# Returning the rows of a mixture-of-experts FFN by scatter as each group of slots is done

## The edit

The normalised rows and the rows in `XS` become 129 words long, and the last word holds the token's number. At the start all slots of two arrays `XS` (one for each FFN) are filled with zero rows whose number points behind the tokens, so that slots without a token can be sent back too. There is no `YS`: when a group's rows are back in `XG`, GpSimd scatters them tile by tile into `BACK`, at the row that the number names. The spill groups move to the head of the order; their computation is still skipped when expert 0 has few tokens, while their loads (issued last) and their 13 scatters (issued first) are made in any case. When all 37 scatters have landed, four direct loads bring `BACK` to `XN` in token order.

```diff
-EGROUPS = [(e, TOKENS + (e - 1) * CAP, [P, P, EREST]) for e in range(1, EXPERTS)] + [(0, 0, [P] * _first)]
-MAIN = len(EGROUPS)
-EGROUPS += [(0, P * t, [P] * min(4, TILES - t)) for t in range(_first, TILES, 4)]
-TAIL = len(EGROUPS) - MAIN
-ALWAYS = EGROUPS[MAIN][1]
+EGROUPS = [(0, P * t, [P] * min(4, TILES - t)) for t in range(_first, TILES, 4)]
+TAIL = len(EGROUPS)
+ALWAYS = EGROUPS[0][1]
+EGROUPS += [(e, TOKENS + (e - 1) * CAP, [P, P, EREST]) for e in range(1, EXPERTS)] + [(0, 0, [P] * _first)]
+ROW = D + 1
+FILL_A = 20
+FILL_B = SLOTS // P - FILL_A
...
-        XN = sb("XN", [P, TILES, D])
+        XNI = sb("XNI", [P, TILES, ROW])
+        XN = XNI[:, :, 0:D]
...
+        XGI = arena[:, 0:GTILES * ROW].rearrange("p (j d) -> p j d", d=ROW)
+        XG = XGI[:, :, 0:D]
+        TOKEN = arena[:, 0:GTILES * ROW].bitcast(I32).rearrange("p (j d) -> p j d", d=ROW)
...
-        XS = dram("XS", [SLOTS, D])
-        YS = dram("YS", [SLOTS, D])
+        XS = [dram(f"XS{f}", [SLOTS, ROW]) for f in range(2)]
+        BACK = dram("BACK", [TOKENS + SLOTS, D])
...
+            for f in range(2):
+                a, b = FILL_A * P, (FILL_A + FILL_B) * P
+                sp.dma_start(XS[f][0:a, :].rearrange("(p j) d -> p (j d)", p=P), fill_a).then_inc(slots_zeroed, 16)
+                sp.dma_start(XS[f][a:b, :].rearrange("(p j) d -> p (j d)", p=P), fill_b[:, 0:FILL_B * ROW]
+                             ).then_inc(slots_zeroed, 16)
+                sp.dma_start(XS[f][b:SLOTS, :], fill_b[0:SLOTS - b, FILL_B * ROW:]).then_inc(slots_zeroed, 16)
 
             def ffn_io(f):
 
                 sp.wait_ge(scattered, 16 * TILES * (f + 1))
-
-                def load(g):
+                for g in [*range(TAIL, len(EGROUPS)), *range(TAIL)]:
                     e, s0, rows = EGROUPS[g]
                     j, full = ETILE[g], sum(r == P for r in rows)
-                    sp.dma_start(XG[:, j:j + full, :], XS[s0:s0 + full * P, :].rearrange("(j p) d -> p j d", p=P)
+                    sp.dma_start(XGI[:, j:j + full, :], XS[f][s0:s0 + full * P, :].rearrange("(j p) d -> p j d", p=P)
                                  ).then_inc(group_loaded[g], 16)
                     if rows[-1] < P:
-                        sp.dma_start(XG[0:rows[-1], j + full, :], XS[s0 + full * P:s0 + full * P + rows[-1], :]
+                        sp.dma_start(XGI[0:rows[-1], j + full, :], XS[f][s0 + full * P:s0 + full * P + rows[-1], :]
                                      ).then_inc(group_loaded[g], 16)
 
-                def store(g):
...
-                with sp.If(more_rows(sp, f)):
-                    for g in range(MAIN, len(EGROUPS)):
-                        load(g)
-                    for g in range(MAIN, len(EGROUPS)):
-                        store(g)
...
+                sp.wait_ge(returned, RETURNS * (f + 1))
+                back = BACK[0:TOKENS, :].rearrange("(t p) d -> p t d", p=P)
+                for g in range(GROUPS):
+                    sp.dma_start(XN[:, 4 * g:4 * g + 4, :], back[:, 4 * g:4 * g + 4, :]).then_inc(gathered[g], 16)
...
-                    pool.indirect_dma_start(out=XS[:, :], out_offset=bass.IndirectOffsetOnAxis(ap=pos[:, t:t + 1], axis=0),
-                                            in_=XN[:, t, :], in_offset=None).then_inc(scattered, 16)
-
-                pool.wait_ge(y_stored, Y_STORES * (f + 1))
-                pool.wait_ge(scattered, 16 * TILES * (f + 1))
-                for t in range(TILES):
-                    pool.indirect_dma_start(out=XN[:, t, :], out_offset=None, in_=YS[:, :],
-                                            in_offset=bass.IndirectOffsetOnAxis(ap=pos[:, t:t + 1], axis=0)
-                                            ).then_inc(gathered[t // 4], 16)
+                    pool.indirect_dma_start(out=XS[f][:, :], out_offset=bass.IndirectOffsetOnAxis(ap=pos[:, t:t + 1], axis=0),
+                                            in_=XNI[:, t, :], in_offset=None).then_inc(scattered, 16)
+
+                for g, (e, s0, rows) in enumerate(EGROUPS):
+                    pool.wait_ge(group_loaded[g], 16 * (1 + (rows[-1] < P)) * (f + 1))
+                    pool.wait_ge(y_ready, len(EGROUPS) * f + g + 1)
+                    for j, r in enumerate(rows, ETILE[g]):
+                        pool.indirect_dma_start(out=BACK[:, :],
+                                                out_offset=bass.IndirectOffsetOnAxis(ap=TOKEN[0:r, j, D:ROW], axis=0),
+                                                in_=XG[0:r, j, :], in_offset=None).then_inc(returned, 16)
```

More of the change, by code:

```diff
@@ L50 @@
 FLOOR = -1.0e38
+MINUS_ONES = float(np.array([0xBF80BF80], np.uint32).view(np.float32)[0])
 SINK_KEY = 3.0e38
@@ L228, in hybrid_block @@
         M = sb("M", [P, BATCH, P])
-        arena = sb("arena", [P, 16000])
+        arena = sb("arena", [P, 16064])
         wa = [arena[:, 1024 * i:1024 * (i + 1)].rearrange("p (c d) -> p c d", d=P) for i in range(4)]
@@ L233, in hybrid_block @@
         wo_t = arena[:, 5120:6144].rearrange("p (c d) -> p c d", d=P)
-        XG = arena[:, 0:GTILES * D].rearrange("p (j d) -> p j d", d=D)
-        XGT = [arena[:, 4736 + 512 * i:4736 + 512 * (i + 1)] for i in range(2)]
-        H = [arena[:, 5760 + 2048 * i:5760 + 2048 * (i + 1)].rearrange("p (f n) -> p f n", f=FC) for i in range(2)]
+        XGI = arena[:, 0:GTILES * ROW].rearrange("p (j d) -> p j d", d=ROW)
+        XG = XGI[:, :, 0:D]
+        TOKEN = arena[:, 0:GTILES * ROW].bitcast(I32).rearrange("p (j d) -> p j d", d=ROW)
+        XGT = [arena[:, 4776 + 512 * i:4776 + 512 * (i + 1)] for i in range(2)]
+        H = [arena[:, 5800 + 2048 * i:5800 + 2048 * (i + 1)].rearrange("p (f n) -> p f n", f=FC) for i in range(2)]
         KR = arena[:, 0:2048]
@@ L250, in hybrid_block @@
         BIAS = [sb(f"BIAS{i}", [P, SEQ], BF16) for i in range(BIASES)]
-        KS = [arena[:, 13952 + 1024 * i:13952 + 1024 * (i + 1)].bitcast(BF16)
+        KS = [arena[:, 14016 + 1024 * i:14016 + 1024 * (i + 1)].bitcast(BF16)
               .rearrange("p (a n) -> p a n", a=2) for i in range(2)]
-        QSw = [arena[:, 9856 + 2048 * i:9856 + 2048 * (i + 1)] for i in range(2)]
+        QSw = [arena[:, 9920 + 2048 * i:9920 + 2048 * (i + 1)] for i in range(2)]
         QS = [v.bitcast(BF16).rearrange("p (a b n) -> p a b n", a=2, b=2) for v in QSw]
@@ L321, in hybrid_block @@
         group_loaded = [sem(f"group_loaded{g}") for g in range(len(EGROUPS))]
-        h_ready, y_ready, y_stored = sem("h_ready"), sem("y_ready"), sem("y_stored")
+        h_ready, y_ready, returned = sem("h_ready"), sem("y_ready"), sem("returned")
         gathered = [sem(f"gathered{g}") for g in range(GROUPS)]
@@ L371, in plan_ffn @@
                     bk.add(("h", f, g, c), "act" if c % 2 else "dve")
-                if g not in (0, MAIN):
+                if g not in (0, TAIL):
                     bk.add(("y", f, g - 1), "act")
-                if g + 1 < n and g + 1 != MAIN:
+                if g + 1 < n and g + 1 != TAIL:
                     bk.add(("gx", f, g + 1), "dve")
                 bk.add(("yT", f, g), "act")
-                if g + 1 in (MAIN, n):
+                if g + 1 in (TAIL, n):
                     bk.add(("y", f, g), "act")
-                if g + 1 == MAIN:
-                    bk.add(("gx", f, MAIN), "dve")
+                if g + 1 == TAIL:
+                    bk.add(("gx", f, TAIL), "dve")
         plan_xt(0)
@@ L435, in hybrid_block @@
         plan_ffn(1)
-        Y_STORES = 16 * sum(1 + (rows[-1] < P) for _, _, rows in EGROUPS)
+        RETURNS = 16 * sum(len(rows) for _, _, rows in EGROUPS)
         block = ctx.enter_context(nc.Block())
@@ L451, in hybrid_block @@
         VALLf = VALL[:, :, :, :, :].rearrange("p n t h v -> p (n t h v)")
+        fill_a = arena[:, 7328:7328 + FILL_A * ROW]
+        fill_b = VALLf[:, 0:(FILL_B + 1) * ROW]
         def stage_indexer(sp, n):
@@ L541, in ffn_io @@
-                for g in range(MAIN):
-                    load(g)
-                for g in range(MAIN):
-                    store(g)
-                with sp.If(more_rows(sp, f)):
-                    for g in range(MAIN, len(EGROUPS)):
-                        load(g)
-                    for g in range(MAIN, len(EGROUPS)):
[L549 to L554, removed]
+                sp.wait_ge(returned, RETURNS * (f + 1))
@@ L556, in _ @@
+                back = BACK[0:TOKENS, :].rearrange("(t p) d -> p t d", p=P)
+                for g in range(GROUPS):
+                    sp.dma_start(XN[:, 4 * g:4 * g + 4, :], back[:, 4 * g:4 * g + 4, :]).then_inc(gathered[g], 16)
             ffn_io(0)
-            sp.wait_ge(y_stored, Y_STORES)
             sp.dma_start(rcos, rope_cos).then_inc(rope_loaded, 16)
@@ L657, in _ @@
             pool.sem_inc(consts_set, 1)
-            pool.memset(arena[:, 9856:9856 + SLOTS // P * D], 0.0).then_inc(arena_zeroed, 1)
-            step(pool.memset(VALL[:, :, :, :, :], 1.0))
```

(57 more changed lines are left out.)

## The computation

```python
counts = jnp.bincount(top1_idx, length=E)
start = jnp.cumsum(counts) - counts
pos_in_group = jnp.arange(T) - start[sorted_e]
keep_sorted = pos_in_group < capacity            # capacity = ceil(T / E * 1.25) = 320
keep = jnp.zeros((T,), bool).at[order].set(keep_sorted)
return jnp.where(keep, top1_idx, 0)
# then, for each token t with its expert e:
h = relu(layernorm(x)[t] @ W1[e] + b1[e])        # 128 -> 512
x[t] += h @ W2[e] + b2[e]                        # 512 -> 128
```

## Baseline

| | us |
|---|---|
| Time, median of 3 runs (lowest to highest) | 897.98 (895.49 to 900.84) |
| The profiled execution's own time | 898.24 |
| Its span | 896.5 |
| PE busy | 667.8 |
| DVE busy | 651.1 |
| ACT busy | 485.5 |
| POOL busy | 405.1 |
| POOL idle before the gathers, waiting for the stores to YS (both FFNs) | 110.7 |
| POOL idle before the scatters, waiting for the slot numbers (both FFNs) | 81.7 |

### Its profile

One profiled execution on the slowest core, in us unless ns is written; L12 is line 12 of the kernel. 1 busy time (PEld: TensorE's weight loads), 2 busy tenths in 40 slices (PEclk: granted clock), 3 DMA queues, 4 the chain that ended last, 5 costly groups with the idle time before them and its releaser, 6 DMA issues. The chain is left out here.

```text
span 896.5 us, 17660 instructions
## 1 busy us (share of the span) xinstructions
PE 667.8 (74%) x5739; PEld 379.9 (42%) x5818; DVE 651.1 (73%) x1926; ACT 485.5 (54%) x1020; POOL 405.1 (45%) x753
## 2 busy tenths in 40 slices
PE   5953397378698898898898898897898897634960
PEld 4752274133244344444444444443443455522740
DVE  4269222469699999999999999999999965691311
ACT  4327033148476676676676676676775774270320
POOL 4213300617888865545555455454554530052005
PEclk9955599689899899999999999999998999555995
DMA  8600211347100090020220200300400023002113
GB/s 247 243 0 19 80 39 33 97 113 178 31 2 2 12 242 1 22 57 1 44 34 2 64 14 2 75 3 2 77 1 2 1 91 99 1 25 84 30 35 91
DMA packets 45089, 49.21 MB, mean 55 GB/s; under 512 B 4500, under 2 KB 35076, under 8 KB 44868
## 3 DMA queue, kind: packets, MB, share of 16 engines
q1 hardware_dynamic: 42948, 43.85, 18.8%
q0 software_dynamic: 2048, 4.20, 1.5%
HBM read 25.78 MB, written 16.74 MB: 47 GB/s over the span
## 5 line engine op out<-in xcount | busy, mean ns | idle before, releaser
L1763 DVE MAX8 top<-W1s 128x8 f32<-128x1024 f32 (+7 forms) x256 | 194.4, 760 | 12.4 <-POOLq L772 3.7
L1074 ACT ACTIVATE W2s<-PS 128x512 f32<-128x512 f32 x288 | 169.1, 596 | 58.6 <-PE PS L1136 55.9
L1136 PE MATMUL PS<-arena 128*128 128x256 bf16 (+7 forms) x896 | 187.1, 290 | 10.7 <-issue 6.2
L1765 DVE MATCH_REPLACE8 W1s<-top,W1s 128x1024 f32<-128x1024 f32 (+7 forms) x256 | 190.1, 742 | 0.0
L1778 DVE CUSTOM_DVE_ANT_0 larger<-PS,GAIN 128x512 bf16<-128x512 f32 (+7 forms) x256 | 108.8, 448 | 25.5 <-PE PS L1136 20.0
L1136 PE MATMUL PS<-W2s,VA 128*9 128x128 f32 x2304 | 112.8, 279 | 12.3 <-ACT W2s L1074 11.2
L1082 ACT ACTIVATE GAIN<-PS 128x512 f32<-128x512 f32 (+4 forms) x176 | 91.4, 519 | 36.7 <-PE PS L1136 21.8
L1136 PEld LDWEIGHTS PS<-arena 128*128 128x128 bf16 (+1 forms) x896 | 89.1, 113 | 51.2 <-issue 8.4
L1136 PE MATMUL PS<-ident_b,BIAS 128*128 128x512 bf16 x210 | 82.9, 395 | 2.3 <-ACT W2s L1074 2.0
L687 POOL DMA_INDIRECT XN<-YS,pos x32 | 30.3, 947 | 119.8 <-DMA YS<-arena 110.7
L806 POOL CAST mh<-mx 128x4 bf16<-128x4 f32 x64 | 12.9, 201 | 139.4 <-DVE mx L1778 139.2
(11 more groups left out here) (194 smaller groups left out, 1177.8 us busy)
## 6 DMA issues: line engine op xcount, KB each, us to landing
arena<-stacks SPq DMA_DIRECT2D x32, 192.0 KB
W1s<-in_L_ffn_W_dram SPq DMA_DIRECT2D x2, 2048.0 KB, 8.9
big<-big SPq DMA_DIRECT2D x32, 128.0 KB, 2.4
stacks<-arena SPq DMA_DIRECT2D x8, 384.0 KB, 2.6
XS<-arena SPq DMA_DIRECT2D x1, 2112.0 KB, 18.7
stacks<-arena SPq DMA_DIRECT2D x8, 256.0 KB, 2.9
arena<-XS SPq DMA_DIRECT2D x14, 128.0 KB, 2.4
YS<-arena SPq DMA_DIRECT2D x14, 128.0 KB, 1.8
```

The lines of the kernel that those rows point to most:

```text
L1074: act.activation(PROB[n % 4], PS[:, 4 + n % 2, :], ACT.Exp, scale=HD ** -0.5).then_inc(prob_ready, 1)
L1136: return pe.matmul(out_, lhsT, rhs, start=start, stop=stop, skip_group_check=True)
L1763: dve.max(top8[:, :], kv).then_inc(top_step, 1)
L1765: dve.match_replace(kv, top8[:, :], kv, TAKEN).then_inc(top_step, 1)
```

## Measured

The kernel now needs 1.6% less time.

The changed kernel took 883.7 us (median of 4 runs, 882.52 to 884.65) against 898.82 us in runs of the kernel before beside them; the ratio is 0.9838, with a 95% interval of 0.9812 to 0.9863. That is 15 us less. The profiled executions have spans of 896.5 and 880.7 us, so they show the same: 15.8 us less.

What follows compares the result with a forecast made beforehand. The prediction took GpSimd's chain of 37 scatters to become the bound in place of TensorE. With 8 us gained in the second FFN, 2 us lost in the first and nothing at the start, net 6 us gained: 892 us, range 884 to 899.

Steps and rivals of the forecast that it cites:

- The start: Before the first scatter at 76.9 us: slot fills of twice the size end well before it and cost nothing.
- The return path: Behind the experts: 37 scatters at 1.26 us take 46.6 us, so GpSimd, not TensorE, becomes the bound.
- The second FFN's tail: End of the second FFN: last rows there at 883.5 us instead of 892.5; after 1 us off, 8 us gained.
- The 1 us taken off: End of the second FFN: 1 us deducted from the gain because all four output stores now bunch.
- The first FFN's tail: Behind the first FFN: second group normalised from about 172.5 us instead of 170.21, 2 us lost.
- The opposing case: Scatters in both FFNs cost 1.5 us instead of 1.26; kernel about 906 us; slower by over 0.5% given 0.13.

## Afterwards

### Why the prediction was wrong

It forecast 892 us, 6 us less than before, with a range of 884 to 899; the kernel took 883.7 us, 15 less than in the runs beside it. The direction was right. One term was put at nothing and two were sized too carefully: of the 9.8 us by which the profiled executions differ more than forecast (15.8 against 6), 5.7 lie ahead of the first FFN, 3.0 in the second FFN's tail and 1.3 behind the first FFN, less 0.2 between the FFNs.

**What moved the time.** Two unrelated things. With only the new return path (scatters and four loads instead of stores and sixteen gathers), and the constants of the attention written as late as before, the kernel took 889.5 us against 897.5: 8.0 us. With only the new start in the kernel before it took 892.2 us: 5.3 us. The first acts at the end of the second FFN, where the stage from the first load to the end of the kernel fell from 79.6 to 68.6 us (69.4 with the return path alone, 79.9 with the start alone); the second before the first FFN, whose first scatter moved from 76.9 to 70.5 us (75.7 and 71.3).

**The start: "fills of twice the size at the start end well before the first scatter and cost nothing". This step failed.** It was asked only what the new fills would add. What the same lines of the diff took away was not asked. Four memsets of GpSimd (2 partitions x 2048 bf16, 7.46 us together) had run from 41.0 to 48.5 us, beside VectorE's normalisation of the second layer norm, on the chain to the first FFN. They stretched its eight instructions from 2.24 us to 6.43 us: while a memset ran, VectorE's instruction did not end, and two of them ended within 0.15 us behind each memset's end. The change moves the constants to 18.5 us, where VectorE waits for TensorE anyway. With the four memsets put back beside the normalisation, it took 6.62 us and the kernel 5.8 us more than with the whole change. The stretch itself is 4.2 of the 5.7 us; the cause of the other 1.5 us is open. Of it, 0.7 us is there already when VectorE starts again at 37.4 us, ahead of these instructions. With the late constants VectorE started there just as early (37.2 us), and without the spill scatters only at 38.5 us (38.1 before), so this is not owed to the memsets. Another 0.9 us goes with TensorE's clock from the third group's transposes on: the granted clock between 49 and 54 us was 0.50 before and 0.59 after, and the transposes took 1.12 us before (at 1.2 GHz) and 0.66 us after. Early constants alone do not bring that either: with only the new start, and no stretched normalisation, the transposes took 1.12 us. The rest of the way to the first load gains 0.6 us ahead of the first scatter and loses 0.7 us behind it.

The Trainium skill, "VectorE: DVE Perf Modes", section on mode 2×_2P, says that a single-source operation such as `tensor_scalar`, with float32 data in SBUF, streams its input through both read ports, and that one with an operand in PSUM can't. The Trainium skill, "GPSIMD Engine Reference", section Key points, says that GpSimd shares its SBUF interfaces with VectorE, with contention for instructions in a 2-port mode or with two SBUF inputs. The traces agree as far as they go: `TENSOR_SCALAR` from SBUF went from 1.12 to 3.66 us for four beside the memsets, while an add with its operand in PSUM took 0.66 us beside the float32 memset before it.

**The return path: GpSimd becomes the bound, 46.6 us for 37 scatters. This step held.** Measured: 46.0 us, issued back to back, and with the 13 scatters of spill tiles left out (which would drop tokens where the spill slots are used) the kernel took 876.4 us, 7.3 less. Without them the last scatter of the second FFN was issued 3.5 us behind the last rows instead of 6.7, as it then waited for TensorE's groups and not for its own queue.

**The second FFN's tail: 8 us gained. Right in kind, too small.** Measured: 11.0. First load to first scatter took 12.0 us (11.4 forecast), first to last scatter's start 45.1, the landing 2.2 (2.5), the four loads until the last add 5.9 (6). From first load to last add that makes 65.2 us instead of 66.6 forecast and 75.7 before: 10.5 us gained and not 9. Most of this difference is one overlap: the landing counts from the start of the last scatter's issue, and the forecast put it behind all 37 scatters of 1.26 us. The 1 us taken off because the output stores now come together was wrong: from the last add's end to the end of the kernel took 2.7 us, before 3.2.

**The first FFN's tail: 2 us lost. Right, a little too much.** Measured: 0.7 us. There the old gathers had been hidden: VectorE and TensorE worked on the first group of rows while the next were being fetched, 5 us apart, and the third group's normalisation waited 3.5 us for ScalarE with its rows already there (4.6 us after the change). The new path delivers all rows at once but the first of them 2.2 us later. So what took 11 us off the last FFN took nothing off the other, in spite of the same change of code.

**The opposing case** (scatters of 1.5 us, from rows of 516 bytes or from running beside VectorE) did not occur on the return path: its scatters took 0.96 us in the median and 0.97 at most. Those of 516-byte rows to `XS` took 0.98 us in the median (0.97 before). Single ones beside VectorE's work took longer, the first of the first FFN 2.09 us (1.51 before).

### What to carry to other kernels

When a diff moves set-up work, look at what ran beside it at its old place, not only at what it costs at the new one: putting 7.5 us of constants on an otherwise idle GpSimd back beside VectorE's normalisation cost the kernel 5.8 us. Of a return path, ask whether the fetch is exposed or is hidden under a consumer that works group by group; the same change gave 11 us in the tail of one FFN and lost 0.7 us in the other. And count all the work that a new chain issues: 13 of 37 scatters in each FFN moved rows that nobody used with these inputs, and the kernel took 7.3 us less without them.

### What the runs showed of the hardware

- A memset of GpSimd cost by its elements per partition, not by its partitions: 2048 float32 took 1.80 us on 32 partitions and 1.81 us on 128, and 2048 bf16 on 2 partitions 1.79 to 1.84 us (beside VectorE's work). Two rows of constants were no cheaper than the whole block.
- Beside those memsets on 2 partitions, a float32 `TENSOR_SCALAR` over 128 partitions, from SBUF to SBUF, did not run slower throughout but ended only once the memset had ended: the longest took 1.90 us beside a memset of 1.84, against 0.35 us alone, and four took 3.66 us against 1.12. Beside the same memsets, `BATCH_NORM_AGGREGATE` kept its 0.38 us.
- An indirect scatter of 64 rows took 0.90 us of GpSimd, one of 128 rows 0.96 us: twice the rows added 0.06 us, and 0.30 us passed between two of them.
